# Align attention and ternary feed-forward: instructions re-ordered on four engines, the sums of squares added on VectorE instead of GpSimd

## What was changed

The lists of TensorE, ScalarE, GpSimd and VectorE are put in another order for groups 0 and 1; groups 2 and 3 keep theirs. The scores of group 2 get a PSUM bank of their own, the waits that guard shared banks follow the new order, and the 28 additions of squares move from GpSimd to VectorE, each behind the split of its tile. GpSimd keeps four of the row tiles and the small powers. The work is otherwise the same.

```diff
-        SCORES = (0, 1, 3, 3)
+        SCORES = (0, 1, 2, 3)
...
 # TensorE
                 turn_a(2)
                 turn_p(0)
+                turn_a(3)
                 values(0)
-                turn_a(3)
                 scores(1)
                 turn_a(4)
+                turn_a(5)
+                scores(2)
                 turn_x(0)
                 turn_p(1)
                 turn_x(1)
                 values(1)
                 up(0, 0)
-                turn_a(5)
                 up(0, 1)
-                scores(2)
+                turn_a(6)
+                turn_a(7)
                 up(0, 2)
-                turn_a(6)
                 up(0, 3)
-                turn_a(7)
                 up(0, 4)
+                up(0, 5)
                 scores(3)
-                up(0, 5)
                 turn_x(2)
                 turn_x(3)
+                turn_p(2)
+                values(2)
                 up(0, 6)
-                turn_p(2)
                 up(0, 7)
-                values(2)
-                for g in range(1, NG):
+                up(1, 0)
+                up(1, 1)
+                turn_p(3)
+                up(1, 2)
+                values(3)
+                up(1, 3)
+                down(0, 0)
+                squares(0)
+                down(0, 1)
+                turn_x(4)
+                turn_x(5)
+                up(1, 4)
+                up(1, 5)
+                up(1, 6)
+                down(0, 2)
+                up(1, 7)
+                down(0, 3)
+                for g in range(2, NG):
...
 # GpSimd
-                side.rows_on_pool(pool, TB + 4, TB + 6)
-                spreads(0)
-                side.rows_on_pool(pool, TB + 6, NT)
-                for g in range(NG):
-                    for f in range(1, FT):
-                        add_square(g, f)
-                        if g == 0 and f == 2:
-                            spreads(1)
-                        if g in (1, 2) and f == 1:
-                            spreads(g + 1)
-                        if g and f == 4:
-                            root(g - 1)
-                root(NG - 1)
+                side.rows_on_pool(pool, TB + 4, NT)
+                for g in range(3):
+                    spreads(g)
+                root(0)
+                spreads(3)
+                for g in range(1, NG):
+                    root(g)
...
 # VectorE
+                def add_square(g, f):
+                    m = g * (FT - 1) + f - 1
+                    dve.wait_ge(h_sq, g * FT + f + 1)
+                    if f > 1:
+                        dve.wait_ge(added, m)
+                    dve.tensor_tensor(total[:, g % 2, :], total[:, g % 2, :], sq[m % 3], ALU.add).then_inc(added, 1)
...
                 moments(0)
-                down_signs(1)
+                front(1)
                 scale_rows(0)
-                front(1)
+                front(2)
                 weigh(1)
...
                 split(1, 1)
-                scale_rows(2)
-                attended(3, 1)
-                for g in range(1, NG):
+                add_square(1, 1)
+                root(0)
+                split(1, 2)
+                add_square(1, 2)
+                moments(3)
+                factors(0)
+                residual(0, 0)
+                low_part(4)
+                split(1, 3)
+                add_square(1, 3)
+                residual(0, 1)
...
+                for g in range(2, NG):
                     for f in range(FT):
-                        if g > 1 or f > 1:
-                            split(g, f)
+                        split(g, f)
+                        if f:
+                            add_square(g, f)
```

More of the change, by code:

```diff
@@ L930, in turn_a @@
                         pe.wait_ge(side.by_pool, 2 * u + 2)
[L931 to L938, removed]
+                    if u >= 6:
+                        pe.wait_ge(x_lo, u - 5)
+                    elif u >= 4:
+                        pe.wait_ge(a_turned, u - 3)
                     turn(u, a_tr)
@@ L943, in scores @@
                     pe.wait_ge(a_turned, 2 * g)
-                    if g == 2:
+                    if g == 3:
                         pe.wait_ge(a_tb, 2)
-                    elif g == 3:
-                        pe.wait_ge(a_used, 3)
                     side.scores(pe, g, SCORES[g]).then_inc(a_ps, 1)
@@ L976, in turn_x @@
                     if u < 2:
-                        pe.wait_ge(a_turned, 3 - u)
+                        pe.wait_ge(a_turned, u + 3)
                     elif u < 4:
@@ L986, in up @@
                     n = g * FT + f
-                    if n < 2:
+                    if n < 3:
                         pe.wait_ge(a_used, n + 1)
@@ L1070, in _ @@
                             down(g - 1, DOWN.index(f))
-                        if g < 3 and f == 4:
-                            turn_x(2 * g + 2)
-                            turn_x(2 * g + 3)
+                        if g == 2 and f == 4:
+                            turn_x(6)
+                            turn_x(7)
                 down(NG - 1, 0)
@@ L1130, in _ @@
                 exps(0)
+                copy_p(0)
                 copy_a(2)
-                copy_p(0)
                 copy_a(3)
@@ L1135, in _ @@
                 side.norm.on_act(act, TB, TB + 4)
+                copy_a(4)
+                copy_a(5)
+                exps(1)
                 rows_x(0)
-                copy_a(4)
-                exps(1)
+                high_part(0)
+                exps(2)
                 copy_p(1)
+                high_part(1)
                 act.activation(table[:, 1:2], K.ones[:, 0:1], ACT.Gelu)
-                high_part(0)
-                high_part(1)
                 hidden(0, 0)
-                copy_a(5)
+                copy_a(6)
+                copy_a(7)
                 hidden(0, 1)
                 hidden(0, 2)
-                copy_a(6)
-                copy_a(7)
-                rows_x(1)
                 hidden(0, 3)
                 hidden(0, 4)
-                exps(2)
-                exps(3)
+                rows_x(1)
                 hidden(0, 5)
                 high_part(2)
+                copy_p(2)
                 high_part(3)
-                copy_p(2)
+                exps(3)
                 hidden(0, 6)
@@ L1160, in _ @@
                 copy_p(3)
-                for g in range(1, NG):
+                hidden(1, 0)
+                hidden(1, 1)
+                rows_x(2)
+                hidden(1, 2)
+                hidden(1, 3)
+                high_part(4)
+                high_part(5)
+                for f in range(4, FT):
+                    hidden(1, f)
+                for g in range(2, NG):
                     for f in range(FT):
                         hidden(g, f)
[L1164 to L1168, removed]
+                        if g == 2 and f == 2:
+                            rows_x(3)
+                        if g == 2 and f == 4:
+                            high_part(6)
+                            high_part(7)
             @block.gpsimd
@@ L1176, in spreads @@
                     pool.tensor_tensor(spread[:, 1, :, t], spread[:, 0, :, t], K.powers[:, :, t], ALU.pow).then_inc(n_pow, 1)
[L1178 to L1183, removed]
                 def root(g):
@@ L1330, in _ @@
                 side.norm.moments(dve, 1)
+                down_signs(0)
                 weigh(0)
-                down_signs(0)
+                side.norm.shift(dve, 1)
                 attended(0, 0)
-                side.norm.shift(dve, 1)
                 attended(0, 1)
                 moments(0)
-                down_signs(1)
+                front(1)
                 scale_rows(0)
-                front(1)
+                front(2)
                 weigh(1)
@@ L1344, in _ @@
                 attended(1, 1)
+                weigh(2)
                 moments(1)
+                down_signs(1)
                 split(0, 0)
-                down_signs(2)
                 scale_rows(1)
                 split(0, 1)
-                front(2)
+                add_square(0, 1)
+                front(3)
                 split(0, 2)
-                down_signs(3)
[L1353 to L1357, removed]
@@ L1358, in _ @@
-                split(0, 5)
-                weigh(2)
+                add_square(0, 2)
+                split(0, 3)
+                add_square(0, 3)
+                down_signs(2)
+                low_part(2)
+                split(0, 4)
+                add_square(0, 4)
+                attended(2, 0)
+                split(0, 5)
+                add_square(0, 5)
+                low_part(3)
+                attended(2, 1)
+                moments(2)
+                split(0, 6)
+                add_square(0, 6)
@@ L1360, in _ @@
+                down_signs(3)
+                split(0, 7)
+                add_square(0, 7)
+                scale_rows(2)
                 weigh(3)
[L1361 to L1364, removed]
+                attended(3, 0)
                 split(1, 0)
```

(33 more changed lines are left out.)

## The computation

```python
def _L2_xattn_ref(ix, iother, W, b):          # "align"
    ex = jnp.einsum('bld,ed->ble', ix, W) + b
    eother = jnp.einsum('bld,ed->ble', iother, W) + b
    attn = jax.nn.softmax(jnp.einsum('bld,bmd->blm', ex, eother), axis=-1)
    return jnp.einsum('blm,bmd->bld', attn, iother)

def _ternary_linear(x, w):
    alpha = jnp.mean(jnp.abs(w))
    w_t = jnp.sign(w) * (jnp.abs(w) > 0.5 * alpha).astype(w.dtype)
    w_q = w + jax.lax.stop_gradient(w_t - w)
    rms = jnp.sqrt(jnp.sum(x * x, axis=-1, keepdims=True)) / jnp.sqrt(jnp.asarray(d, x.dtype))
    return jnp.einsum('bsd,fd->bsf', x / (rms + EPS), w_q)

def _L2_ffn_ref(x, w_up, w_down):              # 256 -> 1024 -> 256
    h = jax.nn.gelu(_ternary_linear(x, w_up), approximate=False)
    return _ternary_linear(h, w_down)
...
x = x + jnp.tanh(g_xattn[2]) * _L2_xattn_ref(_layernorm(x, axis=-1), ctx_1024, L2_xattn_W, L2_xattn_b)
x = x + jnp.tanh(g_ffn[2]) * _L2_ffn_ref(_layernorm(x, axis=-1), L2_ffn_w_up, L2_ffn_w_down)
```

## Where the time went without the edit

| what | us |
|---|---|
| median of three runs | 1144.47 |
| the profiled execution's own time | 1140.0 |
| its span | 1138.2 |
| PE / DVE / ACT / POOL busy in the span | 984.7 / 638.3 / 409.2 / 313.4 |
| the block that the change acts on | 599.4 to 734.7 |

### Its profile

One profiled execution on the slowest core, in us unless ns is written; L12 is line 12 of the kernel. 1 busy time (PEld: TensorE's weight loads), 2 busy tenths in 40 slices (PEclk: granted clock), 3 DMA queues, 4 the chain that ended last, 5 costly groups with the idle time before them and its releaser, 6 DMA issues. The chain is left out here.

```text
span 1138.2 us, 16296 instructions
## 1 busy us (share of the span) xinstructions
PE 984.7 (87%) x5468; PEld 765.8 (67%) x5469; DVE 638.3 (56%) x1284; ACT 409.2 (36%) x654; POOL 313.4 (28%) x288
## 2 busy tenths in 40 slices
PE   4899999979999998577687778779995799999995
PEld 2678878768888886456475667758784466666663
DVE  5768759931222216698776676747685533333331
ACT  2644521211111115686564746255451122121210
POOL 3000001124454431510302345410000244444442
PEclk9999999989999999799895879979997799999998
DMA  4600040126666632020000100026115222222221
GB/s 135 203 1 20 20 131 19 38 74 171 207 170 189 200 56 77 1 74 1 0 1 1 37 1 1 1 78 248 39 38 167 61 45 46 46 46 46 45 43 19
DMA packets 67811, 79.62 MB, mean 70 GB/s; under 512 B 12656, under 2 KB 52171, under 8 KB 67755
## 3 DMA queue, kind: packets, MB, share of 16 engines
q1 hardware_dynamic: 54123, 60.27, 16.0%
q0 software_dynamic: 13632, 18.62, 9.4%
HBM read 60.73 MB, written 17.83 MB: 69 GB/s over the span
## 5 line engine op out<-in xcount | busy, mean ns | idle before, releaser
L2676 PE MATMUL ps<-w_L_ffn_w,room 128*128 x312 | 148.6, 600 | 0.6 <-DVE room L2837 0.6
L269 POOL TENSOR_TENSOR norm_vec<-norm_vec,powers 128x4 f32<-128x4 f32 (+3 forms) x27 | 28.6, 1062 | 376.5 <-DVE norm_vec L263 375.6
L2640 POOL DMA_INDIRECT out_x<-f_yo,f_give x39 | 61.9, 1588 | 122.8 <-DVE f_yo L2854 120.0
L2473 DVE TENSOR_TENSOR room<-room,ps 128x1024 f32<-128x1024 f32 x24 | 29.3, 1220 | 110.8 <-PE ps L2265 57.6
L2742 ACT ACTIVATE room<-ps 128x512 f32<-128x512 f32 x39 | 23.3, 597 | 181.2 <-PE ps L2676 181.2
L2676 PEld LDWEIGHTS ps<-w_L_ffn_w,room 128*128 128x128 f32 x312 | 56.9, 193 | 42.0 <-issue 40.0
L2274 PE MATMUL ps<-b_room,room 128*128 128x256 f32 x384 | 85.0, 379 | 0.0
L2240 POOL DMA_INDIRECT acc_rows<-f_eo,f_idx x32 | 52.4, 1637 | 100.5 <-DVE f_eo L2502 51.2
L2274 PEld LDWEIGHTS ps<-b_room,room 128*128 128x128 f32 x384 | 72.9, 190 | 9.9
L430 PE MATMUL ps<-a_vblk,a_pT 128*128 128x51 f32 (+1 forms) x640 | 76.9, 277 | 0.0
L430 PEld LDWEIGHTS ps<-a_vblk,a_pT 128*128 128x128 f32 (+1 forms) x640 | 76.2, 196 | 0.4 <-issue 0.2
(11 more groups left out here) (380 smaller groups left out, 2116.7 us busy)
## 6 DMA issues: line engine op xcount, KB each, us to landing
w_L_ffn_w<-in_L_ffn_w SPq DMA_DIRECT2D x24, 512.0 KB, 8.8
b_room<-in_L_ffn_Wg SPq DMA_DIRECT2D x16, 512.0 KB, 4.7
b_room<-in_L_ffn_Wu SPq DMA_DIRECT2D x16, 512.0 KB, 6.1
b_room<-in_L_ffn_Wd SPq DMA_DIRECT2D x16, 512.0 KB, 6.0
xn_rows<-xn_sb SPq DMA_DIRECT2D x8, 512.0 KB, 2.9
x_sb<-in_x SPq DMA_DIRECT2D x4, 512.0 KB, 6.6
xn_sb<-in_L_ffn_w SPq DMA_DIRECT2D x2, 1024.0 KB, 7.5
x_sb<-acc_rows SPq DMA_DIRECT2D x4, 512.0 KB, 5.6
```

Source lines behind the costliest of these rows:

```text
L2473: dve.tensor_tensor(hT[p][:, :, :].rearrange("p a c -> p (a c)"), ge[p][:, :], ps[:, 2:4, :].rearrange("p a c -> p (a c)"), ALU.mult).then ...
L2640: pool.indirect_dma_start(out_rows[:, :], bass.IndirectOffsetOnAxis(ap=give[:, j:j + 1], axis=0), yo[j % 2][:, :], None, compute_op=ALU.ad ...
L2676: m = pe.matmul(ps[:, banks[p], :], xsT[p][:, i * P:(i + 1) * P], w[:, e, i, :], start=(i == 0), stop=(i == KT - 1))
```

## On the chip

Run time went down by 2.3%.

The changed kernel took 1117.93 us, the median of four runs (1116.69 to 1120.61), beside 1145.12 us for the kernel before: a ratio of 0.9771 with a 95% interval of 0.9743 to 0.9799. That is 27 us faster. The forecast was 1137 us with a range of 1126 to 1147, so the direction was right and the size was off by more than a factor of three.

What follows compares the result with a forecast made beforehand. Chains between engines were taken to bound the block's first two stretches, with TensorE close only in the last. Gains of 4.5, 4.1 and some 4 us less about 5 us left about 8 us: 1137 us, range 1126 to 1147.

Steps and rivals of the forecast that it cites:

- net load on VectorE of about 10 us: In the block: 28 additions add about 19 us to VectorE, some 8 to 10 us of stretching goes; mostly into idle time.
- 5 us of lost time: Groups 0 and 1: about 5 us are lost where VectorE, with the additions, now sets the pace.
- 8 to 10 us of lengthened instructions: VectorE's splits, up to 1.66 us instead of 0.69 while GpSimd added: some 8 to 10 us of stretching expected to go.
- The sum: Over the block: holes of 4.5 and 4.1 us and some 4 us of clock gained, about 5 us lost, leaving about 8 us.
- VectorE waited 6.00 us for a power that GpSimd had queued behind additions of squares: In the block, VectorE's wait for a power in GpSimd's queue: 6.00 us, in a chain that the new order cuts.
- TensorE stood 4.48 us at the scores of group 2, which shared a bank: TensorE at the scores, held by a shared bank: a 4.48 us hole that the new order gains.
- the two chains of the forecast: Two visible chains between engines, both cut by the new order: VectorE's 6.00 us power wait, TensorE's 4.48 us scores wait.
- the two holes of 4.5 and 4.1 us: TensorE's waits at the scores (4.48 us) and later for a residual whose scale came through GpSimd's queue (4.14 us), both gained.
- 4 us of clock: TensorE ran at the lower clock for some microseconds after such holes; estimated at another 3 to 5 us, some 4 gained.

## Afterwards

### Why the prediction had the direction right and the size wrong

The main cause of the 27 us is twofold, and each half was run alone: GpSimd's additions had made VectorE's own instructions longer, by 14.8 us in the block, and the old order of the lists kept TensorE waiting up to group 1, most of all ahead of `values`. Moving the 28 additions from GpSimd to VectorE in the old order gave 12.6 us (1142.65 to 1130.02 us); the new order with the additions left on GpSimd gave 10.0 us (1142.65 to 1132.7 us); both together give 27. The three stretches of the block, in us of one profiled execution each, cut at the first squares of groups 1 and 2:

| kernel | to group 1 | group 1 | groups 2, 3 and end | block |
|---|---|---|---|---|
| before | 53.3 | 32.5 | 49.5 | 135.4 |
| old order, additions on VectorE | 48.6 | 27.6 | 43.3 | 119.6 |
| new order, additions on GpSimd | 46.5 | 24.1 | 48.8 | 119.4 |
| changed kernel | 46.4 | 22.2 | 43.5 | 112.0 |
| changed kernel and 28 spare additions on GpSimd | 49.4 | 26.2 | 54.8 | 130.3 |
| the same, spare additions of 4 columns | 46.3 | 22.1 | 43.5 | 111.9 |

The order works where it was changed, up to group 1, and gives nothing behind it (43.3 against 43.5 with the additions moved). In the old order the additions work in all three stretches; in the new order moving them gives nothing up to group 1 and 5.3 us in groups 2 and 3, where they are nearly the whole gain.

- **The prediction charged the move with a net load on VectorE of about 10 us, and 5 us of lost time.** This step failed. The additions cost what was said: 28 of 0.685 us, 19.2 us. But what went away was mis-sized: 8 to 10 us of lengthened instructions were expected, and 14.8 us went (the durations of VectorE's instructions other than the additions add up to 102.3 us in the block before, and to 87.4 us with the additions on VectorE in the old order). VectorE's busy time, which counts overlaps once, rose from 94.1 to 95.6 us. So the net load was 1.5 us, not 10, and the charge of 5 us became a gain of 12.6 us. The sum counted the lengthening only against VectorE's load and gave it no price in time.
- **Why the size was missed.** The forecast took its 8 to 10 us from the longest split, 1.66 us against 0.69. The 32 splits lost only 3.7 us together. The largest part stood in instructions that it did not look at: of twelve on 4 columns eight took 1.18 to 1.27 us instead of 0.16 to 0.23, 8.3 us in all, and a rounding took 1.50 instead of 0.42. Two of these stood in the chain that makes the scale of a residual, and were 2.0 of the 4.14 us that TensorE waited for it; with the additions moved in the old order that wait was still 3.76 us, so little of the gain of 12.6 us came from there.
- **That GpSimd's work holds VectorE by itself was shown in two runs.** With 28 additions of spare data on GpSimd beside the changed kernel, which nobody waits for, the time rose from 1117.9 to 1137.9 us, and VectorE's busy time by 18.4 us, as much as the block (18.3 us). With the same 28 instructions 4 columns wide (0.21 us instead of 1.04 us) it was 1120.2 us. The trace of the kernel before shows which instructions are held. Of those that VectorE began while an addition on GpSimd had over 0.2 us still to run, 18 ended a fixed time behind its end: 0.02 to 0.03 us on 4 columns, 0.29 us the rounding, 0.55 us the splits and one like them. The other 16, with an input from PSUM, reciprocals and the statistics of a row, took their usual time. The Trainium skill, "SBUF — State Buffer", section "Who interferes with whom", says that VectorE and GpSimd share a port pair which is held for a whole instruction, that VectorE meets it with two inputs from SBUF or in copies, casts and scalar operations that use both ports, and that an instruction with at most one SBUF input outside those modes does not contend. By that rule the trace agrees: splits, additions, roundings and small scalar operations were lengthened, while the residuals, whose other input lies in PSUM, took 467 to 484 ns in the kernel before and 468 to 483 ns beside the spare additions.
- **"VectorE waited 6.00 us for a power that GpSimd had queued behind additions of squares" was right as a row and wrong as a price.** With this power alone put ahead of the additions, VectorE's waits for such powers fell from 9.5 to 3.9 us, and the kernel took 1140.8 us, a ratio of 0.9991 (0.9965 to 1.0017). VectorE's held instructions took part of it back: its busy time in the block rose from 94.1 to 97.8 us. Beside the spare additions VectorE waited 1.4 us for GpSimd's powers in the whole block while the time rose by 20 us. The queue was a small part.
- **"TensorE stood 4.48 us at the scores of group 2, which shared a bank" named the wrong group and the wrong half.** These were the scores of group 3, which waited for bank 3 until the softmax of group 2 had read it. That read stood behind the 6.00 us wait in VectorE's list, so the two chains of the forecast are one. In the changed kernel, where group 2 has a bank of its own, the scores start without a wait; but with the bank still shared the wait was 0.31 us once the additions were moved, and 1.89 us with the one power moved. The new order was not needed for this.
- **The order's half came out near its forecast, by luck.** The forecast gave it the two holes of 4.5 and 4.1 us and 4 us of clock, 12.6 us, and it is 10.0 us alone and 12.1 us on top of the moved additions (1130.0 to 1117.9 us). But the first hole goes with the additions alone. What the traces show to go with the order are other waits of TensorE: ahead of `values` they came to 5.5 us before, to 6.2 us with the additions alone moved, and to 0.7 us in both kernels of the new order; for the first residuals to 4.1, 3.8, and 1.6 or 0.2 us. A wait for the attention's last rows ahead of the first `down` grew from 0.8 us to 5.2 us with the order alone, and to 3.3 us in the changed kernel. No run took these calls back alone, so this part is read from the traces and not shown.
- **The clock.** TensorE's busy time in the block, for the same matmuls, fell from 106.2 to 99.8 us; the granted clock went from 0.68 to 0.71 and from 0.79 to 0.92 in the first two stretches. Some 4 us were forecast, for the order. With the order alone the busy time was 100.8 us, with the additions alone moved 97.2 us, so these 6 us are not the order's own.
- **What stays open.** No single call of the new order was found that carries its gain. Making the scale of group 0 and its first residual earlier, in the old order with the additions on VectorE, left the time at 1128.6 us (1130.0 without), since the hole of 3.76 us only split into 0.98 and 2.56 us. And the blocks and the medians don't agree to the microsecond, so how far the two halves overlap stays open: in the blocks of the profiled executions they won 15.8 us (additions) and 16.0 us (order) alone and 23.4 us together, in the medians 12.6, 10.0 and 27 us. Beside the 1142.65 us that the two single halves are compared with, the changed kernel is 24.7 us faster. With the order alone the block began at 606.2 us instead of 599.5, in code that no kernel here changes, and in both half-changed kernels what follows the block took 407 us instead of 403; why was not tried.

### What to carry to other kernels

Before work is put on GpSimd because it is idle, add up how much longer VectorE's instructions are while GpSimd runs (their minimum or a run without that work against the mean, for every line, the small ones too): here that came to 14.8 us, most of what the work costs on VectorE itself (19.2 us of durations, 14.9 us of busy time). An addition of spare data, wide and then 4 columns, tells such holding from waits in a queue with two runs. And price a wait by what ends behind it: a 6 us wait that vanished gave 2 us in the medians, within their noise.

### What was not expected of the hardware

A VectorE instruction on 4 columns took 1.23 us instead of 0.16 when it began just behind an addition on GpSimd, and ended within 0.03 us of it. In the kernel before, all 18 instructions that were held ended a fixed time behind the addition, whenever they had begun (0.55 us for a split, whose whole duration is 0.69 us undisturbed). Additions on GpSimd that no engine waited for cost 20 us of 1118, about 0.7 us each (20 / 28), beside their own median of 1.04 us.
